# Cross-attention in a fused decoder layer: context folded into per-head values, one head per interval

**Profile.** The page is one execution under the profiler, slowest core; times in us unless marked ns, Lnnn a source line. Parts: engine busy times, 40 slices in busy tenths (PEclk is TensorE's granted clock), DMA queues, the critical chain, the costliest instruction groups (busy, mean ns, idle before and its releaser), DMA issues. The chain is left out here.

```text
span 1431.9 us, 19664 instructions
## 1 busy us (share of the span) xinstructions
PE 1304.9 (91%) x5696; PEld 856.2 (60%) x5696; DVE 1236.2 (86%) x2308; ACT 931.5 (65%) x2074; POOL 859.6 (60%) x621
## 2 busy tenths in 40 slices
PE   4128999999999999999999999999999999999995
PEld 3015566666666666666666666666666666666664
DVE  3988889898999989898999989899999989887543
ACT  4435666776767676776767677676767677664443
POOL 2876766667656666666656666766666666761000
PEclk9556999999999999999999999999999999999998
DMA  7030302121020302121030302121030302100000
GB/s 238 23 122 4 122 5 92 36 90 42 27 99 4 123 8 90 41 90 37 10 121 5 122 9 89 41 78 49 5 126 5 114 14 89 38 4 1 5 0 8
DMA packets 33931, 79.75 MB, mean 56 GB/s; under 512 B 4864, under 2 KB 16448, under 8 KB 33824
## 3 DMA queue, kind: packets, MB, share of 16 engines
q1 hardware_dynamic: 33376, 78.29, 16.4%
q10 hardware_dynamic: 448, 0.20, 0.1%
HBM read 75.86 MB, written 2.62 MB: 55 GB/s over the span
## 5 line engine op out<-in xcount | busy, mean ns | idle before, releaser
L1234 POOL TENSOR_TENSOR hc<-hst,c_all 128x512 f32<-128x512 f32 x248 | 326.3, 1316 | 377.7 <-DVE hst L1335 377.7
L426 PE MATMUL gb<-p_t,ctx 128*97 128x512 f32 x1024 | 527.9, 597 | 5.4 <-ACT g_t L966 5.4
L1227 POOL TENSOR_TENSOR db<-dtu,b_all 128x512 f32<-128x512 f32 x256 | 410.5, 1607 | 1.3
L1361 DVE TENSOR_REDUCE mx<-sm 128x1 fp32r<-128x1024 f32 x256 | 311.7, 1218 | 88.9 <-PE sm L438 87.5
L839 ACT ACTIVATE p_t<-st 128x512 f32<-128x512 f32 x512 | 296.1, 591 | 132.8 <-PE st L418 129.5
L1335 DVE TENSOR_TENSOR_SCAN hst<-da,db 128x512 f32<-128x512 f32 x256 | 336.3, 1313 | 5.3 <-POOL db L1227 4.2
L416 PE MATMUL st<-q_hi,key_hi 97*128 97x512 f32 x512 | 286.5, 560 | 3.7 <-ACT p_t L839 3.0
L847 ACT ACTIVATE da<-dt,a_neg 128x255 f32<-128x255 f32 x512 | 229.4, 499 | 12.7 <-POOL dt L1269 11.5
L417 PE MATMUL st<-q_lo,key_hi 97*128 97x512 f32 x512 | 203.6, 398 | 0.0
L418 PE MATMUL st<-q_hi,key_lo 97*128 97x512 f32 x512 | 202.4, 395 | 0.0
L438 PE MATMUL sm<-key_hi,q_hi 96*128 96x512 f32 x512 | 189.2, 451 | 7.1 <-DVE mx L1361 3.6
(11 more groups left out here) (156 smaller groups left out, 1782.6 us busy)
## 6 DMA issues: line engine op xcount, KB each, us to landing
b_all<-bc_rows SPq DMA_DIRECT2D x64, 512.0 KB, 6.5
c_all<-bc_rows SPq DMA_DIRECT2D x64, 512.0 KB, 7.3
x_t<-in_x_t SPq DMA_DIRECT2D x16, 128.0 KB, 2.0
x_tok<-in_x SPq DMA_DIRECT2D x16, 128.0 KB, 2.2
out<-out_tok SPq DMA_DIRECT2D x16, 128.0 KB, 4.8
w<-in_w SPq DMA_DIRECT2D x2, 512.0 KB, 7.1
p_t<-in_wq_t SPq DMA_DIRECT2D x1, 512.0 KB, 6.0
p_t<-in_wo SPq DMA_DIRECT2D x1, 512.0 KB, 7.6
```

Of the source, the lines that this page charges most:

```text
L426: m = mm(gb[0:CD + 1, :], ctx_1[:, kt, :], p_t[:, kt, :, :].rearrange("p a q -> p (a q)"), start=kt == 0, stop=kt == KT - 1)
L1227: tt(db[:, n % RING], dtu[:, :, :], b_all[:, n:n + 1, :].to_broadcast([128, CT, L]), ALU.mult).then_inc(db_ready, 1)
L1234: tt(hc[:, n % RING], hst[:, n % RING], c_all[:, n:n + 1, :].to_broadcast([128, CT, L]), ALU.mult).then_inc(hc_ready, 1)
L1361: v.tensor_reduce(mx[:, qt, CD:CD + 1], sm[:, :], AX.X, ALU.max).then_inc(max_ready, 1)
```

**Old kernel.**

- median of 3 runs: 1432.12 us (1431.32 to 1434.19)
- profiled execution, its own time: 1433.71 us
- its span: 1431.9 us
- mean granted clock of TensorE: 0.962
- TensorE, matmul: 1304.9 us busy, 91%
- VectorE: 1236.2 us busy, 86%
- ScalarE: 931.5 us busy, 65%
- GpSimd: 859.6 us busy, 60%

**Task.**

```python
# state-space block: 256 channels, 16 states, scan over 256 tokens
dA = jnp.exp(dt[..., None] * A)
h = dA_t * h + dBu_t                       # step of the scan
y = jnp.einsum('lbin,bln->bli', h_seq, Cm) + u * D
...
# cross-attention
sim = jnp.einsum('hid,hjd->hij', qh, kh) * SCALE
mean = jnp.mean(sim, axis=-1, keepdims=True)
sim = (sim - mean) * ATTN_MATRIX_SCALE + mean
attn = jax.nn.softmax(sim, axis=-1)
out = jnp.einsum('hij,hjd->hid', attn, vh)
return jnp.einsum('bni,iq->bnq', out, Wout) + bout
...
# experts: the best two of eight by a sigmoid router
a = jnp.square(jax.nn.relu(h))
y = jnp.einsum('etw,ewd->etd', a, W2e)
out = jnp.einsum('etd,te->td', y, cw)
...
x = _layernorm(x + _L0_attn_ref(...))
x = _layernorm(x + _L0_xattn_ref(...))
x = _layernorm(x + _L0_ffn_ref(...))
```

**Modification.** Each interval now takes one head over all eight key tiles: a score chunk is two key tiles of 256 columns each. The product of context and folded value matrix is computed once, before the first head, for all heads (`values`, with a column of ones for the sum of the exponentials). Two 128x129 sums per head are formed from the exponentials in one bank (`z_bank`), with the exponentials as the stationary side; the weighing into `gb`, the copy to `g_t` and the second product are gone. The queries have a bank of their own (`qb`). The lag of one interval is dropped, and the row maximum is found one interval ahead. The order of the blocks on every engine is written anew, the router moves from interval 4 to 3, the attention's sum `acc` has two buffers, and several tiles share memory, the raw first expert weights with the exponentials among them. The last hunk shows the new order of VectorE in interval 4 as an example.

```diff
-LAG = 1
-ROUTE_SLOT = 4
+ROUTE_SLOT = 3
...
-        gb = psum("gb", [128, 512])
-        qz = psum("qz", [128, 512])
+        qb = psum("qb", [128, 512])
+        z_bank = psum("z_bank", [128, 512])
+        z = z_bank[:, 0:QT * (H + 1)].rearrange("p (q c) -> p q c", q=QT)
...
+        values = sb("values", [128, KT, HEADS, H + 1])
...
-        p_t = sb("p_t", [128, KT, 2, L])
+        p_t = sb("p_t", [128, 2, KT, L])
+        w1 = unfolded[:, 0:E * W]
...
+            def fold_values(kt):
+                for f in range(2):
+                    if kt:
+                        pe.wait_ge(values_set, 2 * kt - 1 + f)
+                    mm(st[f][:, :], ctx_t[:, 128 * kt:128 * kt + 128], wvo[:, 4 * f:4 * f + 4, :].rearrange("p h c -> p (h c)"),
+                       start=True, stop=True).then_inc(values_full, 1)
...
             def scores(g, h, c):
-                mm(st[c % 2][:, :], key_hi[:, ks], hi, start=True, stop=False)
-                mm(st[c % 2][:, :], key_hi[:, ks], lo, start=False, stop=False)
-                mm(st[c % 2][:, :], key_lo[:, ks], hi, start=False, stop=True).then_inc(st_full, 1)
+                for a in range(2):
+                    ks, part = slice(128 * (2 * c + a), 128 * (2 * c + a) + 128), st[c % 2][:, L * a:L * a + L]
+                    mm(part, key_hi[:, ks], q_hi[:, h % 2, :], start=True, stop=False)
+                    mm(part, key_hi[:, ks], q_lo[:, h % 2, :], start=False, stop=False)
+                    m = mm(part, key_lo[:, ks], q_hi[:, h % 2, :], start=False, stop=True)
+                m.then_inc(st_full, 1)
...
-            def weigh(g, h, c, pairs):
-                m = mm(gb[0:CD + 1, :], ctx_1[:, kt, :], p_t[:, kt, :, :].rearrange("p a q -> p (a q)"), start=kt == 0, stop=kt == KT - 1)
-                if kt == KT - 1:
-                    m.then_inc(g_full, 1)
+            def weigh(g, h, c):
+                pe.wait_ge(p_ready, CH * g + c + 1)
+                if c == 0:
+                    if due(past := g):
+                        pe.wait_ge(acc_added, past)
+                for kt in (2 * c, 2 * c + 1):
+                    for qt in range(QT):
+                        m = mm(z[:, qt, :], p_t[:, h % 2, kt, 128 * qt:128 * qt + 128], values[:, kt, h, :],
+                               start=kt == 0 and qt == 0, stop=kt == KT - 1 and qt == QT - 1)
+                if c == CH - 1:
+                    m.then_inc(z_full, 1)
...
-                    def output_of_head():
-                            for qt in range(QT):
-                                m = mm(qz[:, (H + 1) * qt:(H + 1) * qt + H + 1], g_t[:, ph % 2, 128 * qt:128 * qt + 128],
-                                       wvo[:, ph, :], start=True, stop=True)
...
             def exp_scores(g, h, c):
+                if g == 0 and c == 0:
+                    act.wait_ge(w1_lo_set, 1)
...
-                    def copy_weighed():
-                            fn(g_t[:, :, :], gb[0:CD + 1, :].rearrange("p (a q) -> p a q", a=2), ACT.Copy).then_inc(g_t_ready, 1)
...
+            def copy_values(kt):
+                for f in range(2):
+                    act.wait_ge(values_full, 2 * kt + f + 1)
+                    fn(values[:, kt, 4 * f:4 * f + 4, 0:H], st[f][:, :].rearrange("p (h c) -> p h c", h=4), ACT.Copy) \
+                        .then_inc(values_set, 1)
...
                     elif h == 4:
-                        probabilities()
+                        experts_of_last()
                         low_query()
                         row_max_0()
-                        scan_a()
+                        scans(12)
+                        add_heads()
                         row_max_1()
-                        add_heads()
-                        scan_b()
-                        rank_and_weights()
-                        add_experts()
-                        experts_of_last()
-                        scan_c()
+                        add_experts(1)
+                        softplus_sums()
+                        scans(13)
```

More of the change, by code:

```diff
@@ L60, in shared_bank_uses @@
     for i in range(-3, B + 2):
[L61 to L64, removed]
+        batch = {"n": i + 3, "f": i + 2, "s": i + 1, "x": i - 1, "o": i - 2}
+        in_order = [(kind, batch[of]) for kind, of in BANK_ORDER]
         uses += [(kind, j) for kind, j in in_order if 0 <= j < B and not (j == B - 1 and kind[:-1] in ("hidden", "outs"))]
@@ L125, in decoder @@
         last_hidden = [st[0], st[1], sm[:, 0:512], sm[:, 512:1024]]
-        last_outs = [gb, qz, mf, gb]
+        last_outs = [z_bank, qb, mf, z_bank]
+        wvo_then_layers = sb("wvo_then_layers", [128, HEADS * H])
+        wvo = wvo_then_layers[0:CD, :].rearrange("p (h c) -> p h c", h=HEADS)
+        relu, hid = (wvo_then_layers[:, lo:lo + 2 * L].rearrange("p (e t) -> p e t", e=2) for lo in (0, 2 * L))
+        ctx_then_acc = sb("ctx_then_acc", [128, KEYS])
+        ctx_t = ctx_then_acc[0:CD, :]
+        acc = ctx_then_acc[:, 0:2 * QT * H].rearrange("p (b q c) -> p b q c", b=2, q=QT)
+        acc2, out_tok = (ctx_then_acc[:, lo:lo + QT * H].rearrange("p (q c) -> p q c", q=QT) for lo in (2 * QT * H, 3 * QT * H))
+        wqk_then_y = sb("wqk_then_y", [128, HEADS * CD])
+        wqk = wqk_then_y[:, :].rearrange("p (h c) -> p h c", h=HEADS)
+        y = wqk_then_y[:, 0:CT * L].rearrange("p (c t) -> p c t", c=CT)
+        res1 = wqk_then_y[:, CT * L:CT * L + QT * H].rearrange("p (q c) -> p q c", q=QT)
         in_w = sb("in_w", [128, 2 * I])
@@ L488, in bank_free, with queries @@
                     pe.wait_ge(mf_drained, past)
-            def queries(i, g, h, nh):
-                if h == HEADS - 1:
+            def queries(i, g, h):
+                if h == 0:
                     pe.wait_ge(mf_drained, use("x1", i + 1))
-                if isinstance(g, int) and g < 0:
+                if g == 0:
                     pe.wait_ge(wqk_lo_set, 1)
[L496 to L500, removed]
+                if due(past := g):
+                    pe.wait_ge(q_lo_ready, past)
+                mm(qb[0:CD, 0:L], wqk_hi[:, h, :], x1_hi[:, :], start=True, stop=False)
+                mm(qb[0:CD, 0:L], wqk_hi[:, h, :], x1_lo[:, :], start=False, stop=False)
+                mm(qb[0:CD, 0:L], wqk_lo[:, h, :], x1_hi[:, :], start=False, stop=True).then_inc(q_full, 1)
             def iteration(i):
@@ L506, in iteration @@
                     experts = valid(je) and not last(je)
-                    g = HEADS * i + h - LAG
-                    hd, nh = (h - LAG) % HEADS, (h + 1) % HEADS
-                    pairs = HEADS // 2 * i + (h - LAG) // 2
+                    g = HEADS * i + h
+                    nh = (h + 1) % HEADS
                     def scores_0():
                         if valid_head(g):
-                            scores(g, hd, 0)
+                            scores(g, h, 0)
                     def transpose_x1():
-                        if valid(js) and h == 7:
+                        if valid(js):
                             pe.wait_ge(normed[0], QT * (js + 1))
@@ L537, in step_projection @@
                     def step_projection():
-                        if valid(jf) and h == 4:
+                        if valid(jf):
                             pe.wait_ge(xn_ready, jf + 1)
@@ L594, in gate_projection, with weigh_1 @@
                             m.then_inc(mf_full, 1)
+                    def weigh_1():
+                        if valid_head(g):
+                            weigh(g, h, 1)
                     def weigh_0():
                         if valid_head(g):
-                            weigh(g, hd, 0, pairs)
+                            weigh(g, h, 0)
                     def out_projection():
-                        if valid(js) and h == 6:
+                        if valid(js):
                             pe.wait_ge(y_ready, js + 1)
@@ L653, in input_projection @@
                     def input_projection():
-                        if valid(jn) and h == 7:
+                        if valid(jn):
                             pe.wait_ge(x_t_loaded, 16 * (jn + 1))
@@ L939, in step_bias @@
                     def step_bias():
-                        if valid(jf) and h == 4:
+                        if valid(jf):
                             if due(past := jf):
-                                act.wait_ge(step_s_ready, past)
+                                act.wait_ge(dt_ready, past)
                             act.wait_ge(mf_full, use("dt", jf))
@@ L997, in gate_terms @@
                     def gate_terms():
-                        if valid(jf) and h == 6:
+                        if valid(jf):
                             act.wait_ge(mf_drained, use("gate", jf))
@@ L1008, in inverse_rms @@
                     def inverse_rms():
-                        if valid(jf) and h == 3:
+                        if valid(jf):
                             act.wait_ge(mf_full, use("mean", jf))
@@ L1025, in exp_2 @@
                         if valid_head(g):
```

(142 more changed lines are left out.)

693 lines of the change are left out of this document (294 added, 399 removed).

**Predicted.** The prediction took TensorE to set the pace, VectorE close behind. About 30 us kept over the batches, 3.4 in the last and 3 to 5 from the earlier start, less a wait, made about 36 us: 1396 us, between 1374 and 1425.

**Outcome.** Change in run time: -1.2%.

| | before | after |
|---|---|---|
| median | 1432.58 us (4 runs, 1431.32 to 1434.19) | 1414.74 us (4 runs, 1414.06 to 1417.12) |
| ratio | | 0.9878, 95% interval 0.9861 to 0.9895 |
| span of the profiled execution | 1431.9 us | 1413.1 us |
| TensorE, matmul | 1304.9 us busy | 1308.6 us busy |
| VectorE | 1236.2 us busy | 1230.2 us busy |

What follows compares the result with a forecast made beforehand.

Steps and rivals of the forecast that it cites:

- The direction: Whole kernel: faster, chance 0.84; within 0.2% 0.04; slower 0.12.
- The saved TensorE work: TensorE, per head: 3.44 + 0.43 us removed, 3.47 added, so 0.40 us saved; 3.2 us per batch as upper bound.
- The weight loads: TensorE's sixteen new 129-column products: 3.47 us per head and no more, if weight loads stay hidden.
- Cutting the score products to 256 columns: TensorE's score products: halving costs nothing, 0.24 us for 512 columns and 0.12 for 256.
- How much of it the batch keeps: Batches: a third to a half lost to TensorE-VectorE waits, about 2 us per batch kept, 30 in all.
- The opening: Before the first heads: heads starting one interval earlier gain some 3 to 5 us, less a wait of the first exponentials.
- ScalarE's first exponentials: Opening: they wait for GpSimd's low weights, which now share their memory, reducing the 3 to 5 us gain; wait unsized.
- The products that compute the values once: Opening: the values computed once fall in TensorE's idle time; no separate size given.
- The end: Last batch, where VectorE is light: 3.4 us gained.
- The way to the slower side: VectorE's queue delays second row maxima and output-bank reading; TensorE stands over 0.5 us per head, about 1445 us; slower 0.12.
- The one output bank: Heads' output sums: VectorE must read the single bank before the next head writes; part of the 1445 us slower case.

**Why the prediction was wrong.**

The direction was right and the measured 1414.7 us lies in the range from 1374 to 1425, but the forecast gain of 36 us was twice the measured 17.8. The miss lies in the batches of the middle, where the forecast let too much of TensorE's saved time through.

**The saved TensorE work: mechanism right, size a little high.** The prediction took 0.40 us off per head, 3.2 us per batch, from 512-column products of 0.86 us scaled to 129 columns. The instructions of the new products follow each other every 112 ns, so sixteen products of two instructions take 3.58 us, not 3.47; the old side was right (eight half-weighings of 432 ns and four of 112 ns, 3.90 us). The work saved is 0.32 us per head, 2.6 us per batch. The weight loads stayed hidden: each is recorded with 192 ns and they overlap. In the Trainium skill, TensorE: Matmul & The Clock Gate (section "Architectural detail: the array is 16× 32×32, not 1× 128×128"), TensorE's queue can pull weight loads ahead of running matmuls; the 112 ns from start to start beside loads of 192 ns agree. Cutting the score products to 256 columns cost next to nothing, as forecast: 117 to 120 ns each against 234 for 512. One reading of the prediction was off: it took TensorE's busy time, 79.5 us of a batch of 81, for its work and so for the pace. Counted from start to start the work was 76.8 us, so the old batch already held 4.3 us in which TensorE stood or changed over.

**How much of it the batch keeps: this step failed.** The prediction let a third to a half of the 3.2 us be lost to waits between TensorE and VectorE and kept 2 us per batch. Measured, the batch went from 81.1 to 80.4 us: 0.69 of 2.6 us kept, three quarters lost. Over the twelve batches of the middle that is 8.3 us where the forecast had 24. The cause was named in the prediction (VectorE's 75 us of work in a shorter batch) but weighed too lightly.

**The main cause of the measured outcome: TensorE and VectorE hand the row scores to each other, and VectorE was nearly full before the change, so most of the time saved on TensorE came back as standing at this hand-over.** TensorE writes the row scores of half a head, VectorE takes their maximum, and only then may TensorE write the next ones. In the middle of the old kernel VectorE was busy 831 of 900 us, and most of its rest was spent waiting for row scores, a wait that the change shortened from 45.5 to 37.9 us while TensorE began to wait for the row maximum, 10.7 us, which it had not done before. Three comparisons show it. With the row maximum cut to half its keys in both kernels, the change was worth 2.09 us per batch and not 0.69: given room on VectorE, four fifths of the saved work were kept. With 2.8 us of TensorE work per batch taken from the old kernel instead, only 0.84 us came back, so that the loss needs neither the new order nor the shorter lead of the maximum. And with VectorE relieved elsewhere, in the sum of the scan's states, the changed kernel's batch fell by 0.20 us for each microsecond cut from the instruction, much as for the maximum (0.22). Neither engine sets the pace alone: a microsecond less on TensorE is worth 0.2 to 0.3 us, one cut from VectorE about 0.2 us in the changed kernel and 0.05 in the old one. The chain that ended last in the changed kernel lies half on TensorE (50%) and over a quarter on VectorE (28%). The order of blocks has a say too: two neighbouring blocks exchanged in TensorE's order and two in VectorE's made the changed kernel 7.2 us slower, with the same work on TensorE and 0.9 us per batch less busy time on VectorE. Some 0.5 us per batch stay lost even with the shorter maximum; where they go, and how the couplings add up to just these shares, was not settled.

**The opening: less than forecast, and what there was came in part by luck.** The prediction gave 3 to 5 us for heads that start one interval earlier, and 2 us for each of the first two batches besides. The scores of the first head start only 2.1 us earlier, at 117.3 instead of 119.4 us, and 1.4 us of this were there from TensorE's first product on, whose input landed earlier. At the 17th head the lead is 4.5 us, where the forecast had 7 to 9. Of the 2.4 us gained between, 2.2 fall in the first batch, in which TensorE's granted clock rose for good from its lower level (1.2 GHz) to its upper (2.4 GHz) at 126 us and not at 132; the prediction did not have this, and no run took it alone. ScalarE's first exponentials did wait for GpSimd's low weights, until 119.6 us. The products that compute the values once fell in TensorE's idle time before the heads, as forecast.

**The end: somewhat more than forecast.** The last batch and what follows it, from the 121st head on, took 5.1 us less against the 3.4 forecast; the batch before it gained 0.9 against 2. VectorE's last scan starts in that earlier batch, so VectorE is light in the last one, as the prediction said, and TensorE's saved 2.6 us count in full at best. Where the rest comes from was not taken apart; the granted clock differs a little there too: it stands at its lower level for some 13 us of the last 25 in the old kernel and for some 11 in the changed one.

**The way to the slower side** (VectorE delays every second maximum, 0.5 us per head, 1445 us) had the right place and the wrong size: TensorE's rest of a batch grew by 1.9 us, 0.24 per head, less than the 0.32 saved. The one output bank was no part of it: the new products waited for VectorE to read it for 3.0 us in the whole run.

**What to carry to other kernels.**

When two engines hand work to each other in fixed orders and the second is busy over nine tenths, as here, do not count on keeping most of what is taken from the first: three cuts of TensorE's work by 2.6 to 2.8 us per batch kept between a fifth and three tenths. Measure it by leaving out an equal amount of the first engine's work in the old kernel: that one run came within 0.15 us per batch of what the change gained. Measure TensorE's load from start to start, not by its busy time, which stayed at 98% of the stretch while 3% of the work went. Read the pace from an instruction that comes once per period; opening, middle and end then separate by themselves.

**What the runs showed of the hardware.**

VectorE and GpSimd got in each other's way on single instructions. In the changed kernel a scan of VectorE and a product of GpSimd that start together once per batch take 2.34 and 1.26 us, where the scan usually takes 1.23 (timeline, start and length in us):

```profile
502.80 1.23 DVE L1353 TENSOR_TENSOR_SCAN hst<-da,db 128x512 f32<-128x512 f32 x1
...
505.70 1.26 POOL L1194 TENSOR_TENSOR db<-dtu,b_all 128x512 f32<-128x512 f32 x1
505.70 2.34 DVE L1353 TENSOR_TENSOR_SCAN hst<-da,db 128x512 f32<-128x512 f32 x1 [0.37 <-ACT da L836]
507.97 1.19 DVE L1379 TENSOR_REDUCE mx<-sm 128x1 fp32r<-128x1024 f32 x1
...
509.31 0.70 PE L445 MATMUL sm<-key_hi,q_hi 96*128 96x512 f32 x2 [0.61 <-DVE mx L1379]
```

In the kernel before it was GpSimd that lost such a pair:

```profile
517.89 2.35 POOL L1227 TENSOR_TENSOR db<-dtu,b_all 128x512 f32<-128x512 f32 x1
517.96 1.21 DVE L1335 TENSOR_TENSOR_SCAN hst<-da,db 128x512 f32<-128x512 f32 x1
```

In both pairs the excess, 1.1 us, is about the length of the other's instruction. In the Trainium skill, SBUF — State Buffer (section "🔬 SBUF: two separate sides"), a VectorE instruction with two inputs in SBUF and a GpSimd instruction that reads SBUF contend for one pair of ports, an exclusive lock: the one that starts first holds it for its whole instruction, and the other stands still. The lengths in both pairs agree with that. Which engine wins does not follow the recorded starts: in the pair of the kernel before, GpSimd's product is recorded 0.07 us ahead of the scan and is the one that took longer; the recorded times of GpSimd are rough. On VectorE the delay goes straight into the next row maximum, and TensorE waits 0.61 us at the end of the lines above. What that collision alone costs was not tried. In the changed kernel with two blocks exchanged on each of TensorE and VectorE no scan of the middle took longer than 1.9 us, and it was slower all the same.
